# Two planes with contiguous rows for the raw Wg and Wu weights of a mixture-of-experts kernel

## The diff under test

The raw tile was laid out as chunk, then Wg's 192 columns and Wu's 192 beside them. Now it is two planes, Wg and Wu, each with its four chunks of 192 in a row, as the matrices lie in DRAM. The hi and lo parts keep their layout, so the copy and the subtraction rearrange on the way. In the overflow block, which reads the raw tile, the 128 columns that go over the border of Wg and Wu are computed in two halves of 64.

```diff
-        raw_gu = [flat(wT[n])[:, 0:2 * NC * FI].rearrange("p (c i) -> p c i", c=NC) for n in ("wq", "wk")]
+        raw_gu = [flat(wT[n])[:, 0:2 * NC * FI].rearrange("p (s c i) -> p s c i", s=2, c=NC) for n in ("wq", "wk")]
...
-                    sp.dma_start(dst[:, :, s * FI:(s + 1) * FI], w[bass.ds(x, 1)].rearrange("o (p c) i -> (o p) c i", c=NC)).then_inc(q, DMA)
+                    sp.dma_start(dst[:, s, :, :], w[bass.ds(x, 1)].rearrange("o (p c) i -> (o p) c i", c=NC)).then_inc(q, DMA)
...
+            def raw_columns(o):
+
+                if o + P <= FI:
+                    return [(0, P, 0, o)]
+                if o >= FI:
+                    return [(0, P, 1, o - FI)]
+                return [(0, FI - o, 0, o), (FI - o, P, 1, 0)]
...
-                for j in range(3):
+                for j in range(2):
                     for s in range(1 if j == 1 else 2):
-                        for c in range(NC):
-                            o = 2 * P if j else s * P
-                            lhsT = raw_gu[0][:, c, o:o + P] if j < 2 else raw_c[:, s, c, :]
-                            last = nc.tensor.matmul(g_bank[j][:, s * P:(s + 1) * P], lhsT, xn1T[:, c, :],
-                                                    start=(c == 0), stop=(c == NC - 1))
+                        for a, b, side, at in raw_columns(2 * P if j else s * P):
+                            for c in range(NC):
+                                nc.tensor.matmul(g_bank[j][a:b, s * P:(s + 1) * P], raw_gu[0][:, side, c, at:at + b - a],
+                                                 xn1T[:, c, :], start=(c == 0), stop=(c == NC - 1))
+                for s in range(2):
+                    for c in range(NC):
+                        last = nc.tensor.matmul(g_bank[2][:, s * P:(s + 1) * P], raw_c[:, s, c, :], xn1T[:, c, :],
+                                                start=(c == 0), stop=(c == NC - 1))
...
-                last = copy(gu[x.par][0][:, :, :], raw_gu[x.par])
+                last = copy(gu[x.par][0][:, :, :].rearrange("p c (s i) -> p s c i", s=2), raw_gu[x.par])
...
-                last = lo(gu[x.par], raw_gu[x.par], lambda t: t[:, :, :])
+                last = lo(gu[x.par], raw_gu[x.par], lambda t: t[:, :, :].rearrange("p c (s i) -> p s c i", s=2))
```

## The computation

```python
def _moe(x2d, Wg, Wu, Wd, cw):
    g = jnp.einsum('th,ehi->eti', x2d, Wg)
    u = jnp.einsum('th,ehi->eti', x2d, Wu)
    a = jax.nn.silu(g) * u * cw.T[:, :, None]
    return jnp.einsum('eti,eih->th', a, Wd)
...
large = _moe(x, Wg, Wu, Wd, cw_large)
small = _moe(x, cWg, cWu, cWd, cw_small)
return (large + SMALL_SCALE * small).reshape(B, S, H)
```

## The kernel as it stood

| what | before |
|---|---|
| median of three runs | 659.55 us (657.89 to 660.52) |
| the profiled execution | 663.67 us, span 661.3 us |
| TensorE matmul busy | 571.1 us (86%) |
| VectorE, ScalarE, GpSimd busy | 423.0, 282.7, 257.2 us |
| DMA packets | 95067, of them 61645 under 2 KB |
| hardware DMA queue q1 | 81280 packets, 78.36 MB, 40.0% of 16 engines |

### Its profile

How to read it: one execution, slowest core, us unless ns; L and a number is a source line. 1 busy time by engine, 2 the same in 40 slices (tenths; PEclk the granted TensorE clock), 3 DMA queues, 4 the chain that set the end, 5 groups by cost and what they waited for, 6 DMA issues and landing times.

```text
span 661.3 us, 13930 instructions
## 1 busy us (share of the span) xinstructions
PE 571.1 (86%) x4734; PEld 488.4 (74%) x4735; DVE 423.0 (64%) x841; ACT 282.7 (43%) x464; POOL 257.2 (39%) x211
## 2 busy tenths in 40 slices
PE   4899898989898897309999999999999999899960
PEld 3587584848575765108999999999999998899850
DVE  2655848575766647485887667767878777686510
ACT  1431222323131311205676556756667666566310
POOL 5001030311203030262466656565676564754430
PEclk9999999989998999758999999999999999999985
DMA  8603030304121000537799999889999899977754
GB/s 304 232 1 114 3 116 1 114 0 113 32 81 35 13 33 1 155 86 221 202 234 228 241 265 217 215 187 253 254 234 226 214 228 268 265 195 180 161 75 146
DMA packets 95067, 101.57 MB, mean 154 GB/s; under 512 B 27853, under 2 KB 61645, under 8 KB 95008
## 3 DMA queue, kind: packets, MB, share of 16 engines
q1 hardware_dynamic: 81280, 78.36, 40.0%
q0 software_dynamic: 13760, 22.86, 19.0%
HBM read 87.75 MB, written 21.02 MB: 164 GB/s over the span
## 4 chain that ended last, share of the span: by engine, by line
PE 48%; issue 24%; DVE 9%; DMA 6%; POOL 6%; ACT 4%; SPq 1%; POOLq 0%; ACTq 0%; DVEq 0%
PE bank L950 11%; PE bank L912 10%; PE bank L924 5%; PE pair L924 5%; PE pair L912 5%; POOL list_scratch L573 3%; PE tpair L686 3%; PE bank L713 2%; PE bank L744 2%; DMA ctx_sb<-xn_scratch,idx 2%; PE tpair L886 2%; DMA x_scratch<-ctx_sb,back 1%; POOL x_scratch L611 1%; ACT gu_hi L1087 1%; DVE cgu_lo L1431 1%
## 5 line engine op out<-in xcount | busy, mean ns | idle before, releaser
L611 POOL DMA_INDIRECT x_scratch<-ctx_sb,back x64 | 127.3, 1989 | 115.4 <-DMA x_scratch<-ctx_sb,back 63.2
L523 POOL TENSOR_TENSOR rstd<-vare,neghalf 128x1 f32<-128x1 f32 x24 | 13.6, 566 | 190.5 <-DVE vare L1184 190.2
L598 POOL DMA_INDIRECT ctx_sb<-xn_scratch,idx x64 | 73.6, 1150 | 34.0 <-issue 25.8
L912 PE MATMUL bank<-xT_hi,gu_hi 128*128 128x208 f32 x256 | 72.9, 285 | 2.6 <-DVE probs_buf L1447 2.6
L912 PE MATMUL bank<-xT_hi,gu_lo 128*128 128x208 f32 x256 | 70.6, 276 | 0.0
L912 PE MATMUL bank<-xT_lo,gu_hi 128*128 128x208 f32 x256 | 70.5, 276 | 0.0
L886 PE MATMUL tpair<-ident,ctx_sb 128*128 128x128 f32 x128 | 33.2, 321 | 22.4 <-DMA ctx_sb<-xn_scratch,idx 22.4
L912 PEld LDWEIGHTS bank<-xT_hi,gu_hi 128*128 128x128 f32 x256 | 49.9, 195 | 3.3 <-DVE probs_buf L1447 2.6
L912 PEld LDWEIGHTS bank<-xT_lo,gu_hi 128*128 128x128 f32 x256 | 49.6, 194 | 0.0
L912 PEld LDWEIGHTS bank<-xT_hi,gu_lo 128*128 128x128 f32 x256 | 49.6, 194 | 0.0
L573 POOL DMA_INDIRECT list_scratch<-entry,slot x32 | 31.7, 992 | 40.6 <-DVE slot L1318 30.9
(11 more groups left out here) (228 smaller groups left out, 1581.1 us busy)
## 6 DMA issues: line engine op xcount, KB each, us to landing
wvT<-in_L_ffn_Wd_dram SPq DMA_DIRECT2D x33, 256.0 KB, 5.3
wvT<-in_L_ffn_Wd_dram SPq DMA_DIRECT2D x66, 128.0 KB, 6.1
ctx_sb<-in_ctx_dram SPq DMA_DIRECT2D x8, 1024.0 KB, 5.3
wqT<-in_L_ffn_Wg_dram SPq DMA_DIRECT2D x17, 384.0 KB, 3.5
wqT<-in_L_ffn_Wu_dram SPq DMA_DIRECT2D x17, 384.0 KB, 4.4
wkT<-in_L_ffn_Wg_dram SPq DMA_DIRECT2D x16, 384.0 KB
wkT<-in_L_ffn_Wu_dram SPq DMA_DIRECT2D x16, 384.0 KB
woT<-in_L_ffn_cWg_dram SPq DMA_DIRECT2D x17, 256.0 KB, 5.3
```

The costliest lines, as they stand in the source:

```text
L523: nc.gpsimd.tensor_tensor(rstd[:, col:col + 1], vare[:, col:col + 1], neghalf[:, :], ALU.pow).then_inc(sig[f"{n}_rstd"], 1)
L598: return nc.gpsimd.indirect_dma_start(dst, None, xn_dram, bass.IndirectOffsetOnAxis(ap=at, axis=0), bounds_check=B * S - 1, oob_is_err=False)
L611: return nc.gpsimd.indirect_dma_start(acc_dram, bass.IndirectOffsetOnAxis(ap=at, axis=0), src, None, compute_op=ALU.add)
L912: last = nc.tensor.matmul(dst, lhsT(pw, c), xT[px][:, c, x.par, :], start=(c == 0 and n == 0), stop=(c == NC - 1 and n == 2))
```

## Measured

Run time went up by 0.65%.

The changed kernel took 666.35 us (median of 20 runs, 662.02 to 670.62) against 661.39 us (20 runs, 657.89 to 669.3) for the kernel before. The ratio is 1.0065, 95% interval 1.0042 to 1.0089: about 4.3 us slower (0.0065 of 661.39; 2.8 to 5.9 us). The ratio compares all runs of one kernel with all runs of the other, so it is not the quotient of the medians, which lie 4.96 us apart. The profiled execution took 668.2 us, its span is 665.9 us.

A forecast was written before the change was run, and what follows sets the result against it. TensorE was taken to set the pace in the expert stage, with gains only at the two ends. Minus 1, minus 1, plus 0.3, or about 1.5 us less, gave 658.1 us, range 654.8 to 661.0.

The forecast's parts named there:

- three terms: Start of the expert stage minus 1 us, additions in the tail minus 1 us, extra overflow matmuls plus 0.3 us.
- the sign of the start: Start of the expert stage: the 4.04 us gather, in the chain while weights load, was to get 1 us shorter.
- The tail: Overflow block at the end: 1 us back from the wait for additions, against about 0.3 us exposed for extra matmuls.
- the additions: Tail: one addition into the scratch ends a 6.23 us wait while overflow weights load; 1 us may come back.
- The four extra matmuls: Overflow block: some 0.9 us more on TensorE, mostly beside the chain of additions, about 0.3 us exposed.
- copy and subtraction: Expert stage, runs of 192 elements instead of 1536: off the path, even 0.1 us more each would hide under TensorE.
- the queue's share of DMA time: Loads of Wg and Wu: share should fall clearly with 3072 byte rows, but is not on the path in the middle.

## Looking back

### Why the prediction was wrong

It said 658.1 us, 654.8 to 661.0, and gave a slower kernel a chance of 0.05; the kernel took 666.35 us, and against the kernel before it lost 4.3 us where 1.5 us of gain was forecast. Part of the distance is where the forecast started: it took 1.5 us (its three terms add up to 1.7) off 659.55 us, the median of three runs of the kernel before, whose median over 20 runs is 661.39 us.

**The main cause.** The load of Wg and Wu for expert 2 is the only one of the 33 that is issued beside the second gather of token rows at the start of the expert stage. Sent in rows of 3072 bytes, it delays that gather. In the traces of before and after, the gather's piece of the chain grew from 4.04 to 4.90 us, and the first 24 products behind it from 3.62 to 4.86 us, because TensorE's clock came up 12.8 us after its first transposition instead of 9.3 us. The first pair of experts was through 2.17 us later (19.27 us from that transposition, against 17.10 us). Of all 33 loads, this one decides. With 768 byte pieces for it alone the changed kernel took 663.49 us (ratio to before 1.0006, 0.9976 to 1.0036). With pieces for all others and long rows for it, it took 665.17 us (1.0039, 1.0007 to 1.0071). With all rows long but that load held back until the gather had landed it took 662.92 us, level with the kernel before (0.9999, 0.9969 to 1.0028).

**The step that failed: the sign of the start.** The prediction saw the gather in the chain while weights were being loaded, took it that shorter DMA work would help it, and put 1 us of gain there; the gather lost 0.86 us. It reckoned with the DMA time that the load takes, not with when that load's bytes come into the engines. The bytes are the same. Both matrices were now issued in 0.82 us instead of 1.23 us, starting 0.04 us before the gather's second half. With the same 768 byte pieces as before but issued over 2.5 us, the gather took 3.04 us, and with the load held back 2.17 us. So in these runs a quicker load beside a gather on which everything waits made that gather slower.

**What it left out: the clock.** The later gather lengthens TensorE's idle gap (5.19 us for 4.25 us), and the products that follow run longer at the lower of its two levels, 1.2 instead of 2.4 GHz: 21 products at about 0.41 us instead of 9, before they take 0.27 us. The mean granted clock from 290 to 312 us fell from 0.71 to 0.59. This adds 1.24 us to a delay of 0.86 us.

**The tail: the wait as forecast, its end not.** One microsecond of gain was forecast for the additions, and the wait did fall by 0.96 us (6.23 to 5.27 us). In the traces of the other kernels, made for the experiments, it is 4.54 to 5.24 us where the overflow block's weights come in long rows (three traces) and 5.02 to 7.24 us where they come in pieces (four). The four extra matmuls were put at 0.9 us, with 0.3 us exposed. Put into the kernel before, the halves did add 0.83 us to the block's products (7.14 for 6.31 us). In the changed kernel's trace these took 2.12 us longer (8.43 us), at a mean granted clock of 0.63 instead of 0.73, and TensorE instead of the additions became the last to finish; with the load for expert 2 held back, the same products took 5.54 us at full clock. So the price of the halves was about right, and the clock, again left out, swung the block by more than that. From the last product of the last expert to the issue of the output store the time grew from 23.31 to 24.05 us, a loss of 0.7 us where a gain of 0.7 us was forecast. But in the other seven traces this stretch lies anywhere from 22.98 to 26.04 us, the longest in a kernel that lost nothing, so the 0.7 us is not shown to come from the change. In the total the halves are small: with whole products in their place and long rows the kernel took 665.9 us, as slow as the changed one.

**What held.** TensorE sets the pace in the middle and never waits for weights there; copy and subtraction take the same time in runs of 192 elements (1481 for 1482 ns, 1753 for 1752 ns); the queue's share of DMA time falls, though only from 40.0% to 38.0%.

**What stays open.** The traces show 2.2 us at the start; the runs show 4.3 us, 2.8 to 5.9. With long rows for the load of expert 2 alone the loss was 2.6 us (0.0039 of 661.98; 0.5 to 4.7), and with that load alone mended nothing was left that the runs can tell (ratios 1.0006 and 0.9999). What adds to the 2.2 us of the start in the changed kernel is not shown. It is not in TensorE's waits for later gathers. From 312 us on these add up to 2.4 us before and 1.9 us after the change, and to 3.6 and 2.8 us with pieces for expert 2 alone and with its load held back, the two kernels with long rows that lost next to nothing. Nor was it tried whether the size of the rows alone, at the same pace of issue, slows the gather, or how much the loads behind that of expert 2, which follow sooner, add to it. The Trainium skill, "DMA: Bandwidth & Descriptors", section "Queues, rings and completion order", says that each DMA engine takes turns between the queues that have work, a packet of several descriptors at a time. If a turn held a set number of rows, longer rows would leave the gather a smaller share; the 4.96 us and 3.04 us of gather with long rows and with pieces would fit that, but the pace of issue differs there too, and no run here shows what a turn holds. The 25344 packets that were saved bought no time, since no load of weights was waited for.

### What to carry to other kernels

Before making a transfer faster, look for the small transfer next to it on which the chain hangs: here loads that were never waited for gained nothing from larger rows, and one of them slowed a gather that was waited for (4.90 us instead of 4.04). A load that is needed only later can be held until that gather has landed; here this took back the loss with one wait (662.92 us instead of 666.35). And when a start-up gap grows, count the products that then run at the low clock as well as the gap.

### What was not expected of the hardware

A gather of the same rows took 2.17 us with no load beside it, 3.04 to 3.26 us beside a load in pieces issued over 2.5 us, 3.92 and 4.04 us beside such pieces issued in 1.23 us, and 4.90 to 5.50 us beside long rows issued in 0.8 us. And a gap of TensorE that was less than a microsecond longer (5.19 us for 4.25 us) went with a clock that came up 3.5 us later. It came up 12.7 to 12.8 us after the first transposition in the three kernels with a gap of 4.97 to 5.69 us, and 9.2 to 9.9 us after it in the six others, with gaps of 2.39 to 4.25 us.
